# A pre-norm layer on eight cores: the attention pass moved ahead of the weight products, and the next tile's projection spread over the router groups

**Profile.** The page is one execution under the profiler, slowest core; times in us unless marked ns, Lnnn a source line. Parts: engine busy times, 40 slices in busy tenths (PEclk is TensorE's granted clock), DMA queues, the critical chain, the costliest instruction groups (busy, mean ns, idle before and its releaser), DMA issues.

```text
span 1005.9 us, 12232 instructions; the slowest of 8 cores (1000.0 to 1005.9 us)
## 1 busy us (share of the span) xinstructions
PE 897.2 (89%) x4604; PEld 411.6 (41%) x4604; DVE 496.5 (49%) x692; ACT 242.5 (24%) x325; POOL 32.6 (3%) x65
## 2 busy tenths in 40 slices
PE   3679888888779699999989989998998998999998
PEld 1234344444344244344434434444443443444443
DVE  0041333223327927736754772673675377275064
ACT  0011223223334440132043023104203302311310
POOL 4000300020000000000000000000000000000000
PEclk9789999999879899989989999999999999999999
DMA  9975791459600200310130040022013002002002
GB/s 144 190 126 83 100 169 26 63 86 194 160 12 11 84 1 1 114 54 1 53 115 1 1 167 1 2 83 85 1 42 126 1 1 84 1 1 84 1 1 84
DMA packets 20793, 64.19 MB, mean 64 GB/s; under 512 B 3584, under 2 KB 3840, under 8 KB 17536
## 3 DMA queue, kind: packets, MB, share of 16 engines
q0 software_dynamic: 8784, 28.10, 17.9%
q1 hardware_dynamic: 11952, 35.31, 9.4%
HBM read 74.72 MB, written 16.78 MB: 91 GB/s over the span
## 4 chain that ended last, share of the span: by engine, by line
PE 79%; DVE 8%; ACT 6%; issue 4%; DMA 3%; POOL 0%; DVEq 0%; ACTq 0%; POOLq 0%
PE pb L436 77%; DMA R1T<-R1T 3%; ACT sq L450 3%; DVE sqt L457 2%; PE pb L434 2%; DVE ybuf L457 1%; DVE P L457 1%; ACT hb L450 1%; DVE sb L457 1%; ACT L450 1%; DVE sqB L457 0%; POOL WQ L427 0%; DVE qkv L470 0%; DVE nvar L457 0%; DVE wg L470 0%
## 5 line engine op out<-in xcount | busy, mean ns | idle before, releaser
L436 PE MATMUL pb<-yn,RF 128*128 128x512 bf16 x512 | 129.9, 408 | 3.2 <-DVE ybuf L457 3.2
L436 PE MATMUL pb<-P,UW 128*128 128x512 bf16 x512 | 123.5, 379 | 2.2 <-DVE P L457 1.8
L450 ACT ACTIVATE hb<-pb,r1b 128x512 bf16<-128x512 f32 x128 | 87.1, 687 | 145.9 <-PE pb L436 145.8
L436 PE MATMUL pb<-yn,XV 128*128 128x512 bf16 x512 | 120.9, 379 | 0.0
L436 PE MATMUL pb<-yn,YW 128*128 128x512 bf16 x512 | 120.9, 379 | 0.0
L436 PE MATMUL pb<-yn,RI 128*128 128x512 bf16 x512 | 117.8, 378 | 0.0
L457 DVE TENSOR_TENSOR ybuf<-ybuf,pb 128x512 f32<-128x512 f32 x128 | 81.2, 684 | 46.9 <-PE pb L436 46.8
L450 ACT ACTIVATE sqB<-ybuf 128x1024 f32<-128x1024 f32 x32 | 33.8, 1057 | 254.2 <-DVE ybuf L457 250.9
L938 DVE TENSOR_TENSOR_SCAN cum<-one,carry,pb 128x512 f32<-128x512 f32 x64 | 81.8, 1278 | 23.9 <-PE pb L436 23.7
L436 PEld LDWEIGHTS pb<-P,UW 128*128 128x128 bf16 x512 | 50.0, 98 | 66.7 <-issue 8.0
L436 PEld LDWEIGHTS pb<-yn,XV 128*128 128x128 bf16 x512 | 50.1, 98 | 60.4
(11 more groups left out here) (142 smaller groups left out, 803.7 us busy)
## 6 DMA issues: line engine op xcount, KB each, us to landing
ybuf<-xT SPq DMA_DIRECT2D x8, 2048.0 KB, 8.8
outT<-ybuf SPq DMA_DIRECT2D x64, 256.0 KB, 2.1
xb<-xT POOLq DMA_DIRECT2D x8, 1024.0 KB, 17.0
WQ<-WQ POOLq DMA_DIRECT2D x8, 256.0 KB, 17.5
R1T<-R1T POOLq DMA_DIRECT2D x2, 1024.0 KB, 36.6
WinvT<-WinvT POOLq DMA_DIRECT2D x8, 256.0 KB, 39.1
Winv<-Winv POOLq DMA_DIRECT2D x8, 256.0 KB, 11.2
WK<-WK POOLq DMA_DIRECT2D x8, 256.0 KB, 29.6
```

Of the source, the lines that this page charges most:

```text
L436: return e.matmul(out.ap, lhsT.ap, rhs.ap, start=start, stop=stop)
L450: P.add("scalar", lambda e: e.activation(out.ap, in_.ap, func, **kw), rd=rd, wr=[out.iv])
```

**Old kernel.**

| what | value |
|---|---|
| time, median of 3 runs | 1007.71 us (1006.7 to 1008.58) |
| the profiled execution's own time | 1007.49 us |
| its span on the slowest core | 1005.9 us |
| PE busy | 897.2 us (89%) |
| DVE busy | 496.5 us (49%) |
| ACT busy | 242.5 us (24%) |
| share of PE in the chain that ended last | 79% |
| granted PE clock, mean of the slowest core | 0.955 |
| first gelu of the first tile on the chain | 345.94 us |

**Task.**

```python
x = x + attn(layernorm(x))      # channel attention: 8 heads of 16 channels
x = x + ffn(layernorm(x))

# attn: b=8, n=4096, dim=1024, inner 128
xn  = x * rsqrt(mean(x*x) + 1e-6) * norm_weight
q, k, v = split(xn @ w_qkv.T)                 # [b, heads, 16, n]
sim = l2norm(q) * exp(temperature) @ l2norm(k).T   # over n: 16 x 16 per head
out = (softmax(sim) @ v) @ w_out.T

# ffn: D=1024, R=64, 8 experts, two branches (fwd, inv)
Q, K = x @ W_Q.T, x @ W_K.T
invQ, invK = Q @ W_inv.T, K @ W_inv.T
branch(Qs, Ks, V, W, U, b):
    prod    = (Qs @ V) * cumsum(Ks @ W, axis=tokens)
    weights = softmax(gelu(Qs @ router_w1.T + b1) @ router_w2.T + b2 + expert_bias)
    return ((prod * weights) @ U + weights @ b) / n_valid
out = (branch(Q, K, ...) + alpha * branch(invQ, invK, ...)) @ W_O.T
```

**Change tried.**

- The attention pass comes first. All eight tiles of x get a bf16 buffer of their own, and the loads of wqkv and x are issued before those of the weights. Its squares are cut into four pieces and taken two tiles ahead, and the Gram products of a tile are issued behind the projection of the next one.
- The weight products follow. The first 24 groups (RF, and the forward half of XV) are made in three calls of `eight`, which holds eight banks and goes over the blocks of the sum outside, the eight output rows inside; W_Q is laid out by rows of blocks for this. The others keep `group`. The Gram matrices are copied out of PSUM before.
- Most of the UW groups and the two bias groups now stand behind `tree(0)`, and they are evacuated by ACT alone.
- In the second stage `proj` of the next tile is cut into its eight channels, one behind each of the first eight router groups; `tree` moves from group 3 to 8, `stats` and `center` from 10 to 13. The small logits products of a router group come two groups later instead of one, so that the last two fall behind the first YW and XV groups. The softmax of the router weights follows there, and the transposition moves from behind the XV group of k=1 to ahead of that of k=2.

```diff
-    w["WQ"] = _blocks(g["L0_ffn_W_Q"], 128)
+    w["WQ"] = _cols(g["L0_ffn_W_Q"])
...
-    wg = at("wg", 3072, F32, X + 40 * K)
+    wg = at("wg", 3072, F32, yw_off)
...
-    xbs = [at("xb0", 4096, BF16, X + 32 * K), at("xb1", 4096, BF16, X + 56 * K),
-           at("xb2", 4096, BF16, X + 96 * K)]
-    qkv = [at(f"qkv{i}", 384, BF16, X + 104 * K + i * 768) for i in range(5)]
-    sqt = at("sqt", 1024, F32, X + 104 * K + 3840)
+    xbs = [at(f"xb{i}", 4096, BF16, X + i * 8 * K) for i in range(8)]
+    qkv = [at(f"qkv{i}", 384, BF16, X + 104 * K + i * 768) for i in range(8)]
+    sqt = at("sqt", 1024, F32, yw_off + 4 * K)
     WQP = 386
     wq = at("wq", 8 * WQP, BF16, uw_off)
     sq16 = at("sq16", 4096, BF16, uw_off + 6176)
-    sb16 = at("sb16", 1024, BF16, uw_off + 6176 + 8192)
-    tA = at("tA", 128, F32, X + 32 * K)
-    simS = at("simS", 128, F32, X + 32 * K + 512)
-    rkb = at("rkb", 128, F32, X + 32 * K + 1024)
-    Ab = at("Ab", 128, BF16, X + 32 * K + 1536)
-    wg16 = at("wg16", 3072, BF16, X + 32 * K)
+    sb16 = [at("sb16a", 1024, BF16, uw_off + 6176 + 8192),
+            at("sb16b", 1024, BF16, wat_off)]
+    tA = at("tA", 128, F32, yw_off + 12288)
+    simS = at("simS", 128, F32, yw_off + 12800)
+    rkb = at("rkb", 128, F32, yw_off + 13312)
+    Ab = at("Ab", 128, BF16, yw_off + 13824)
+    gS = at("gS", 384, F32, yw_off + 14336)
+    wg16 = at("wg16", 3072, BF16, uw_off + 6176)
...
-    def evac(out, in_, scale=None):
+    def evac(out, in_, scale=None, eng=None):
         flip[0] ^= 1
-        if flip[0]:
+        if flip[0] if eng is None else eng == "scalar":
...
-    cast(Vf(), "Vf", 0, 4096)
-    for a in range(8):
-        cast(WQ(a * 1024, (a + 1) * 1024), "WQ", a * 1024, (a + 1) * 1024)
-    cast(R1T(0, 4096), "R1T", 0, 4096)
-    dma("sync", wg(), dw["wqkv"])
-    cast(R1T(4096, 8192), "R1T", 4096, 8192)
-    for a in range(8):
-        cast(WinvT(a * 1024, (a + 1) * 1024), "WinvT", a * 1024, (a + 1) * 1024)
-    cast(Vix(), "Vix", 0, 4096)
+    dw["x"] = dx
+
+    def loadx(t):
+        cast(xbs[t](), "x", t * 4096, (t + 1) * 4096)
+
+    dma("gpsimd", wg(), dw["wqkv"])
+    cast(xbs[0](0, 2048), "x", 0, 2048)
+    cast(xbs[0](2048, 4096), "x", 2048, 4096)
+    for t in range(1, 8):
+        loadx(t)
+    for k in range(8):
+        cast(WQ(k * 1024, (k + 1) * 1024), "WQ", k * 1024, (k + 1) * 1024)
+        cast(R1T(k * 512, (k + 1) * 512), "R1T", k * 512, (k + 1) * 512)
+    for k in range(4):
+        cast(R1T(4096 + k * 1024, 5120 + k * 1024), "R1T", 4096 + k * 1024, 5120 + k * 1024)
...
+    def eight(dsts, lhs, rhs):
+        bs = [bank() for _ in range(8)]
+        for k in range(8):
+            for a in range(8):
+                mm(bs[a](), lhs(a, k), rhs(k), k == 0, k == 7)
+        for a in range(8):
+            evac(dsts(a), bs[a]())
...
-    def xvf(a):
-        group(row(XV, a, 0), lambda k: blk(WQ, a, k), lambda k: row(Vf, k, 0, 512, 512))
-
-    def rf(a, hf):
-        group(row(RF, a, hf * 512), lambda k: blk(WQ, a, k),
-              lambda k: R1T(hf * 4096 + k * 512, hf * 4096 + (k + 1) * 512))
+    def r1t(hf):
+        return lambda k: R1T(hf * 4096 + k * 512, hf * 4096 + (k + 1) * 512)
 
     def hmat(a, hf):
-        def rhs(k):
-            v = WQ(hf * 4096, (hf + 1) * 4096)
-            ap = v.ap.rearrange("p (a k n) -> p a k n", a=4, k=8)[:, :, k, :]
-            return _V(ap, v.iv)
-        group(row(Hm, a, hf * 512), lambda k: blk(WinvT, a, k), rhs)
+        group(row(Hm, a, hf * 512), lambda k: blk(WinvT, a, k), lambda k: row(WQ, k, hf * 512))
...
-    def uw(a, hf):
+    def uw(a, hf, eng=None):
         group(row(UW, a, hf * 512), lambda k: blk(U, a, k), wot(hf),
-              alpha() if a >= 4 else None)
-
-    def bw(hf):
+              alpha() if a >= 4 else None, eng)
+
+    def bw(hf, eng=None):
         group(biasW(hf * 512, (hf + 1) * 512), lambda k: bTb(k * 128, (k + 1) * 128),
-              wot(hf), asc())
-
-    for a in range(8):
-        xvf(a)
-    for a in range(8):
-        rf(a, 0)
-
-
-    for c in range(8):
-        vts(wg(c * 384, (c + 1) * 384), wg(c * 384, (c + 1) * 384), gamma(c, c + 1), ALU.mult)
-    vcopy(wg16(), wg())
-    bm = bank()
-    for c in range(8):
-        mm(_V(bm().ap[:, 0:384], bm().iv), onesD(), wg16(c * 384, (c + 1) * 384), c == 0, c == 7)
-    wq3 = wq().re("p (c n) -> p c n", c=8)
-    vtt(_V(wq3.ap[:, :, 0:384], wq3.iv), wg().re("p (c n) -> p c n", c=8),
-        _V(bm().ap[:, 0:384].unsqueeze(1).broadcast_to([128, 8, 384]), bm().iv), ALU.subtract)
-    vset(_V(wq3.ap[:, :, 384:386], wq3.iv), 1.0 / 1024.0)
-
-    for a in range(8):
-        rf(a, 1)
...
-    def a_front(t):
-        xb = xbs[t % 3]
-        act(sq16(), xb(), AF.Square)
+    grams = {}
+
+    def squares(t):
+
+        xb = xbs[t]
+        s3 = sqt()
+
+        def sq(i):
+            act(sq16(i * 1024, (i + 1) * 1024), xb(i * 1024, (i + 1) * 1024), AF.Square)
+
+        def s0():
+            sq(0)
+            sq(1)
+
+        def s1():
+            sq(2)
+            vtt(s3, sq16(0, 1024), sq16(1024, 2048), ALU.add)
+
+        def s2():
+            sq(3)
+            vtt(s3, s3, sq16(2048, 3072), ALU.add)
+
+        def s4():
+            vtt(sb16[t % 2](), s3, sq16(3072, 4096), ALU.add)
+        return [s0, s1, s2, s4]
...
+    def project(t):
+        xb = xbs[t]
         bs = []
         for j in range(4):
             b = bank(pin=True)
@@ -639,20 +644,13 @@
                    xb(c * 512 + j * 128, c * 512 + (j + 1) * 128),
                    wq(c * WQP, c * WQP + 385), c == 0, c == 7, loose=True)
             bs.append(b)
-        s3 = sqt()
-        vtt(s3, sq16(0, 1024), sq16(1024, 2048), ALU.add)
-        vtt(s3, s3, sq16(2048, 3072), ALU.add)
-        vtt(sb16(), s3, sq16(3072, 4096), ALU.add)
+        sb = sb16[t % 2]
         for j in range(4):
             b = bs[j]
             for h in range(2):
                 mm(_V(b().ap[:, 385:386], b().iv),
-                   sb16(h * 512 + j * 128, h * 512 + (j + 1) * 128), onesD(0, 1),
+                   sb(h * 512 + j * 128, h * 512 + (j + 1) * 128), onesD(0, 1),
                    False, h == 1, loose=True)
-        held[t] = bs
-
-    def a_mid(t):
...
-    def a_back(t):
+    def gram(t):
         tiles = held.pop(t)
+        G1, G2 = grams["q"], grams["k"]
...
+    bgain = {}
+
+    def gain():
+        for c in range(8):
+            vts(wg(c * 384, (c + 1) * 384), wg(c * 384, (c + 1) * 384), gamma(c, c + 1),
+                ALU.mult)
+        vcopy(wg16(), wg())
+
+    def means():
+        bgain["b"] = bm = bank(pin=True)
+        for c in range(8):
+            mm(_V(bm().ap[:, 0:384], bm().iv), onesD(), wg16(c * 384, (c + 1) * 384),
+               c == 0, c == 7)
+
+    def centre():
+        bm = bgain.pop("b")
+        wq3 = wq().re("p (c n) -> p c n", c=8)
+        vtt(_V(wq3.ap[:, :, 0:384], wq3.iv), wg().re("p (c n) -> p c n", c=8),
+            _V(bm().ap[:, 0:384].unsqueeze(1).broadcast_to([128, 8, 384]), bm().iv),
+            ALU.subtract)
+        vset(_V(wq3.ap[:, :, 384:386], wq3.iv), 1.0 / 1024.0)
+        unpin(bm)
+
+
+    grams["q"] = bank(pin=True)
+    grams["k"] = bank(pin=True)
+    gain()
+    means()
+    centre()
+    for f in squares(0) + squares(1):
+        f()
+    for t in range(8):
+        project(t)
+        if t + 2 < 8:
+            for f in squares(t + 2):
+                f()
+        if t:
+            gram(t - 1)
+    for k in range(4):
+        cast(Vf(k * 1024, (k + 1) * 1024), "Vf", k * 1024, (k + 1) * 1024)
+    cast(Vix(), "Vix", 0, 4096)
     for a in range(8):
-        hmat(a, 0)
-        hmat(a, 1)
-    for a in range(8):
-        cast(Winv(a * 1024, (a + 1) * 1024), "Winv", a * 1024, (a + 1) * 1024)
...
-    a_front(0)
-    for a in range(8):
-        ri(a, 0)
-        if a == 1:
-            a_mid(0)
-        if a == 3:
-            a_back(0)
...
-    a_front(6)
-    a_mid(6)
-    a_back(6)
-    a_front(7)
-    a_mid(7)
-    a_back(7)
+        cast(WinvT(a * 1024, (a + 1) * 1024), "WinvT", a * 1024, (a + 1) * 1024)
+    gram(7)
+    G1, G2 = grams["q"], grams["k"]
+    acopy(gS(0, 256), _V(G1().ap[:, 0:256], G1().iv))
+    vcopy(gS(256, 384), _V(G2().ap[:, 0:128], G2().iv))
+    unpin(G1)
+    unpin(G2)
...
+    eight(lambda a: row(RF, a, 0), lambda a, k: row(WQ, k, a * 128, 128), r1t(0))
...
+    eight(lambda a: row(RF, a, 512), lambda a, k: row(WQ, k, a * 128, 128), r1t(1))
...
+    eight(lambda a: row(XV, a, 0), lambda a, k: row(WQ, k, a * 128, 128),
+          lambda k: row(Vf, k, 0, 512, 512))
+
+    todo = [(hmat, a, hf) for a in range(8) for hf in range(2)]
+    todo += [(ri, a, hf) for hf in range(2) for a in range(8)]
+    todo += [(xvi, a) for a in range(8)]
+    todo += [(wiy2, a) for a in range(8)]
+    todo += [(ywf, a) for a in range(8)]
+    todo += [(ywi, a) for a in range(8)]
+    done = [0]
+
+    def groups(n, between=()):
+        between = list(between)
+        for i in range(n):
```

(253 more changed lines are left out.)

**Effect.** The kernel now needs 3.4% less time.

The changed kernel took 973.81 us (median of 4 runs, 973.08 to 975.86) against 1008.14 us for the kernel before on the same chip (median of 4, 1006.7 to 1009.99): a ratio of 0.9662, 95% interval 0.964 to 0.9684. That is 34 us faster, about half of the 71 us that were forecast, and above the forecast range of 915 to 962 us. (The experiments further down were timed against 1007.14 us for the kernel before, the median of seven executions, one of which, at 1035.71 us, was in the slower state in which the cores of one die show a lower clock.)

What follows compares the result with a forecast made beforehand. TensorE was taken to bound both stages, with its idle time and the lower clock that follows to be won. 312 us to the second stage plus 8 x 78 gave 936, about 937 us with the end; range 915 to 962.

Steps and rivals of the forecast that it cites:

- 78 us a tile: Second stage: expected time of one tile after the change, about 7 us less, seven times, from 85.3 us.
- two removals: Second stage: spreading the projection takes away the wait at the tile's start; logits two groups late remove the router's-end wait.
- the sum of the first stage: First stage: 32 us start, 84 attention tiles, 186 weight groups, 10 stalls; second stage starts near 312 us instead of 340.
- The other terms of the first stage: First stage: 32 us for wqkv, first x and gain chain; eight attention tiles at 10.5 us; 106 weight groups at 1.75 us.
- The way to be slower: Attention pass: gaps halve TensorE's clock, x late, 17 us a tile; softmax and transposition stall tiles; about 1030 us; slower 0.04.

**Why the prediction was right or wrong.**

**The main cause of the measured 34 us.** It is the second stage, and in it one wait at the start of each tile. Before, ACT had the squares of the next tile's projection in its queue ahead of the first gelu, and they waited for eight VectorE additions; behind the last square came a load of ACT's activation table, 1.28 us. TensorE ran out of work for 3.1 us until that gelu came, and the router groups behind it were slow (in one tile two of them, 3.57 and 3.08 us instead of 1.89, at a granted clock of 0.54). The new second stage put alone into the kernel before took 971.86 us against 1007.14; the whole change took 973.81 against 1008.14. The stage itself went from 665.9 to 631.1 us.

**The second stage: right in mechanism, too generous in size.** The forecast was 78 us a tile, 624 us for eight; measured were 79.0 on average and 631.1 us, 7 us more. It also said about 7 us less in each of seven tiles; the average was 4.7 (83.7 to 79.0). The tile of 85.3 us from which it worked was the longest of the kernel before: the wait and the slow groups behind it came in full in three tiles, the last two tiles took 80 us. The wait was put down to the squares alone; the table load of 1.28 us that stands between them and the gelu was not in it.

It named two removals as if each did its own share: the projection spread over the router groups ends the wait at the tile's start, and later logits end the one at the router's end. The runs show that they overlap. Spreading alone took 972.16 us, later logits alone took 976.26 us, both together 971.86 us. Either one brings the stall at the start to 1.4 us or less, and that is nearly all. The short wait at the router's end (about 0.8 us a tile) that the later logits removed came back as up to 1.5 us of the second YW group waiting for the softmax (9.0 us in all), which fits that the second part adds nothing that can be measured.

**A third of it was the clock.** With the spread projection alone waits for a gelu fell from 27.8 to 7.3 us, 20.5 us, and the kernel became 35.0 us faster. The second stage also begins about 3 us earlier (337.4 us instead of 340.0), with tile 1's projection no longer ahead of the first router group. The remaining 11 or 12 us fit the slow groups behind the six waits, 11.3 us, which are gone; the granted clock of the stage was 0.98 before and 1.00 after. The Trainium skill ("TensorE: Matmul & The Clock Gate", "What's actually happening") says that "the default state is throttled, and activity releases the throttle"; the traces agree in that the clock fell behind idle time of TensorE: in the groups behind five of the six pauses of 3.1 us it was 0.54 to 0.73, in part at its lower level, 1.2 GHz, and behind six pauses of 1.4 us it stayed at 1.00. Why it also stayed at 1.00 behind the last pause of 3.1 us is open.

**The first stage: wrong, by one missing term.** The forecast had the second stage start at 312 us instead of 340; it started at 343.2. The step that failed is the sum of the first stage, 32 us of start, eight tiles of 10.5 us and 196 us of weight products, which has no wait for a load in it because all weights were held to be loaded long before. It counted the loads of wqkv, x and the weights and left out a small one, the 32 KB bf16 identity with which v is transposed. The change issues it behind x, W_Q and the router weights, as the 31st load of its queue, where each load is issued only when the one 14 places ahead has landed. In the kernel before the first transposition came at 126 us and the load landed at 64.9, so the place did not matter; now TensorE is ready for the first at 37 us and the load landed at 96.4. TensorE stood still for 59.5 us in one piece. With that one load moved to the head of the queue the kernel took 920.71 us, 53 us less, and the second stage began at 287.1 us. So the rewritten first stage is worth about 50 us (920.71 us against 971.86 for the same second stage behind the old first one), and the change as made threw all of it away. How much of the 50 comes from the attention pass at the front, and how much from the other order of the weight products and their loads, no run separates.

**The other terms of the first stage were too dear.** With the identity in time the pass began at 23.3 us, not 32. Its eight tiles took 73.8 us, not 84: squares, additions and statistics of one tile lie beside the projection of the next, and TensorE pauses at most 3.6 us between. The weight products took 190.0 us where 196 were counted. Together that is 287.1 us, 25 us below the 312 that were forecast. So the miss is 56 us of wait left out, 25 us of caution the other way, and 6 us too little for the second stage and the end: 937 + 56 - 25 + 6 = 974, the measured span. That the first two partly cancel is luck.

**The way to be slower.** It was said that TensorE at half clock and x arriving late could make the tiles of the pass 17 us long. Neither came: in the run with the identity first the whole pass took 73.8 us, 9.2 a tile, at a granted clock of 0.93, and TensorE had no wait for x at all. The softmax behind the first YW and XV groups did cost something, 1.3 us a tile, not what was won.

**What to carry to other kernels.**

When a stage is moved to the front of a kernel, list every operand of its first steps, the constants too, and read for each when its load is issued and lands in the queue's new order: a 32 KB load behind 14 MB (here wqkv, x, W_Q and the router weights) comes as late as the 14 MB. When an engine's queue holds work for the next tile ahead of a result that TensorE needs soon, look for the pause at that point; here either less work ahead of it or more distance to the consumer removed nearly all of it, and doing both brought no second gain. Look at what ACT must do between that work and the result too, as the table load here. A pause of 3.1 us on TensorE cost up to double here, 1.9 us more on average, because groups behind it ran at a lower clock. And read such a cost from all tiles: one tile, the longest, gave 7 us a tile where the average was 4.7.

**What the hardware showed that was not expected.**

- Equal pauses did not cost the same. Behind six pauses of 3.12 us at the same place of the program TensorE lost 2.8, 2.8, 2.9, 1.3, 1.6 and 0 us in slow groups. Behind six pauses of 1.40 us, with the logits late, it lost nothing. The sum of the waits for a gelu fell as well (27.8 to 8.4 us), so the runs don't show what length of pause is the limit.
- A 32 KB load landed in 3.5 us at the head of the queue and in 20.6 us behind weight loads, and its issue itself was 74 us later (75.8 against 1.5), since the loads ahead of it had to land to free a semaphore. More than three quarters of its delay was in getting it issued, not in the transfer.
- While x and the first weights landed at about 160 GB/s with the DMA engines fully busy, TensorE went through the attention pass without waiting for x: 59.5 us of the same traffic passed once beside an idle TensorE and once beside one busy for 45.4 us, at 161 and 165 GB/s.
